# A residual layer with a low rank term: the bias moved ahead of group 1, three u and z buffers, and fewer first loads

## What was changed

The second x chunk and v of groups 0 to 3 come in one transfer, and so does W. cond and fc_bias are one array, laid out on the host, and it is the fourth load. VectorE computes the bias around the first chunk of group 1, and SyncE issues the bias rows of group 0 ahead of group 3's loads and those of groups 1 and 2 between and behind them. u_hi, u_lo_bias, z1_hl and z1_sel have three buffers, and the waits for their release name a group one earlier; VectorE writes the selector rows of the third. For the last group GpSimd splits v without a wait for x_lo, and ScalarE splits u ahead of the rounding of z1.

```diff
-PIECES = {"x0": (0, N), "x1": (N, N), "v": (X_LEN, V_LEN), "u": (X_LEN + V_LEN, U_LEN)}
+PIECES = {"x0": (0, N), "x1v": (N, N + V_LEN), "u": (X_LEN + V_LEN, U_LEN)}
 WARM_UP = 13
 LOOKAHEAD = 5
 YBUFS = 3
-
-
-def low_rank_layer(nc, packed, wT, cond, fc_bias, out):
+UBUFS = 3
+ZBUFS = 3
...
             def load_bias_rows(g):
                 for half in range(2):
                     at = QR + half * QB
-                    sp.dma_start(f32(flat(u_lo_bias[g % 2][at:at + QB, :, :])),
-                                 f32(bias_hl[QB * g:QB * (g + 1), half, :])).then_inc(bias_rows[g % 2], 16)
+                    sp.dma_start(f32(flat(u_lo_bias[g % UBUFS][at:at + QB, :, :])),
+                                 f32(bias_hl[QB * g:QB * (g + 1), half, :])).then_inc(bias_rows[g % UBUFS], 16)
 
             def store(g):
                 sp.wait_ge(added, g + 1)
                 sp.dma_start(out[g], x_of(g)).then_inc(stored, 16)
 
-            for c in range(C):
-                load_piece(0, f"x{c}")
-                sp.dma_start(w_raw[:, c, :], wT[:, c, :]).then_inc(w_landed[c], 16)
-            load_piece(0, "v")
+            load_piece(0, "x0")
+            sp.dma_start(w_raw[:, :, :], wT).then_inc(w_landed, 16)
+            load_piece(0, "x1v")
+            sp.dma_start(cond_fc[:, :], cond_fc_bias).then_inc(cond_landed, 16)
             for g in (1, 2):
-                for piece in ("x0", "x1", "v"):
+                for piece in ("x0", "x1v"):
                     load_piece(g, piece)
-            sp.dma_start(cond_sb[:, :], cond).then_inc(cond_landed, 16)
-            sp.dma_start(fc_sb[:, :], fc_bias[None, :].to_broadcast([G * QB, D])).then_inc(fc_landed, 16)
             for g in range(2):
                 load_piece(g, "u")
             sp.wait_ge(bias_lo_ready, 1)
-            for g in range(2):
-                load_bias_rows(g)
-            for piece in ("x0", "x1", "v"):
+            load_bias_rows(0)
+            for piece in ("x0", "x1v"):
                 load_piece(3, piece)
+            load_bias_rows(1)
             for g in (2, 3):
                 load_piece(g, "u")
+            load_bias_rows(2)
             for g in range(EARLY, LOOKAHEAD):
                 load(g)
 
             for g in range(G - 2):
                 if EARLY <= g + LOOKAHEAD < G:
                     load(g + LOOKAHEAD)
-                if g + 2 < G:
+                if g + UBUFS < G:
                     sp.wait_ge(y_done, g + 1)
-                    load_bias_rows(g + 2)
+                    load_bias_rows(g + UBUFS)
...
                 pool.wait_ge(v_hi_ready, g + 1)
-                if g >= EARLY:
+                if EARLY <= g < LAST:
...
             def round_z1(g):
                 act.wait_ge(z1_masked, g + 1)
-                if g >= 2:
-                    act.wait_ge(y_done, g - 1)
-                nc.scalar.copy(z1_hl[g % 2][0:QR, :], pz[g % 2][0:QR, :]).then_inc(z1_hi_ready, 1)
+                if g >= ZBUFS:
+                    act.wait_ge(y_done, g - ZBUFS + 1)
+                nc.scalar.copy(z1_hl[g % ZBUFS][0:QR, :], pz[g % 2][0:QR, :]).then_inc(z1_hi_ready, 1)
                 act.wait_ge(z1_hi_ready, g + 1)
-                nc.scalar.copy(z1_sel[g % 2][0:QR, :], f32(z1_hl[g % 2][0:QR, :])).then_inc(z1_sel_ready, 1)
+                nc.scalar.copy(z1_sel[g % ZBUFS][0:QR, :], f32(z1_hl[g % ZBUFS][0:QR, :])).then_inc(z1_sel_ready, 1)
...
             split_w(0)
+            split_w(1)
             split_x_chunk(0, 1)
-            split_w(1)
             split_v(0)
...
-            for g in range(4, LAST):
+            for g in range(4, LAST - 1):
                 split_x(g + 1)
                 split_v(g + 1)
                 gelu(g - 2)
                 split_u(g)
                 round_z1(g)
+            split_x(LAST)
+            split_v(LAST)
+            gelu(LAST - 3)
+            split_u(LAST - 1)
+            round_z1(LAST - 1)
+            split_u(LAST)
             round_z1(LAST)
             gelu(LAST - 2)
-            split_u(LAST)
             gelu(LAST - 1)
...
+            def selector_rows(s):
+                nc.vector.tensor_copy(
+                    z1_sel[s][QR:QR + BIAS_ROWS, :].rearrange("p (q b f) -> p q b f", q=NQ, f=F),
+                    row4[QR:QR + BIAS_ROWS, :].unsqueeze(1).unsqueeze(3).to_broadcast([BIAS_ROWS, NQ, QB, F])
+                ).then_inc(last_sel_rows, 1)
...
+            selector_rows(ZBUFS - 1)
             split_x_chunk(0, 1)
-            for c in range(C):
-                split_x_chunk(1, c)
+            dve.wait_ge(cond_landed, 16)
+            nc.vector.tensor_tensor(bias[:, :].rearrange("p (q d) -> p q d", q=NQ),
+                                    cond_fc[:, 0:NQ * D].rearrange("p (q d) -> p q d", q=NQ),
+                                    cond_fc[:, NQ * D:].unsqueeze(1).to_broadcast([G * QB, NQ, D]),
+                                    ALU.add).then_inc(bias_ready, 1)
+            dve.wait_ge(bias_ready, 1)
+            nc.vector.tensor_copy(bias_hl[:, 0, :], bias[:, :]).then_inc(bias_hi_ready, 1)
+            split_x_chunk(1, 0)
+            dve.wait_ge(bias_hi_ready, 1)
+            nc.vector.tensor_tensor(bias_hl[:, 1, :], bias[:, :], f32(bias_hl[:, 0, :]),
+                                    ALU.subtract).then_inc(bias_lo_ready, 1)
+            split_x_chunk(1, 1)
             dve.wait_ge(mask_ready, 1)
             mask_z1(0)
             split_x_chunk(2, 0)
-            dve.wait_ge(cond_landed, 16)
-            dve.wait_ge(fc_landed, 16)
-            nc.vector.tensor_tensor(bias[:, :].rearrange("p (q d) -> p q d", q=NQ),
-                                    cond_sb[:, :].rearrange("p (q d) -> p q d", q=NQ),
-                                    fc_sb[:, :].unsqueeze(1).to_broadcast([G * QB, NQ, D]),
-                                    ALU.add).then_inc(bias_ready, 1)
-            dve.wait_ge(bias_ready, 1)
-            nc.vector.tensor_copy(bias_hl[:, 0, :], bias[:, :]).then_inc(bias_hi_ready, 1)
-            dve.wait_ge(bias_hi_ready, 1)
-            nc.vector.tensor_tensor(bias_hl[:, 1, :], bias[:, :], f32(bias_hl[:, 0, :]),
-                                    ALU.subtract).then_inc(bias_lo_ready, 1)
             split_z1(0)
```

More of the change, by code:

```diff
@@ L29, with low_rank_layer @@
 YBUFS = 3
-def low_rank_layer(nc, packed, wT, cond, fc_bias, out):
+UBUFS = 3
+ZBUFS = 3
+def low_rank_layer(nc, packed, wT, cond_fc_bias, out):
     with ExitStack() as ctx:
@@ L49, in low_rank_layer @@
         v_hl = [sb(f"v_hl{s}", [P, C * NQ, 2, QR], F32R) for s in range(2)]
-        u_hi = [sb(f"u_hi{s}", [P, NQ, D], F32R) for s in range(2)]
-        u_lo_bias = [sb(f"u_lo_bias{s}", [P, NQ, D], F32R) for s in range(2)]
+        u_hi = [sb(f"u_hi{s}", [P, NQ, D], F32R) for s in range(UBUFS)]
+        u_lo_bias = [sb(f"u_lo_bias{s}", [P, NQ, D], F32R) for s in range(UBUFS)]
         z1_rest = [sb(f"z1_rest{s}", [P, N], F32) for s in range(2)]
[L53 to L57, removed]
+        z1_hl = [sb(f"z1_hl{s}", [P, N], F32R) for s in range(ZBUFS)]
+        z1_sel = [sb(f"z1_sel{s}", [P, N], F32R) for s in range(ZBUFS)]
+        cond_fc = sb("cond_fc", [G * QB, (NQ + 1) * D], F32)
         bias = sb("bias", [G * QB, NQ * D], F32)
@@ L72, in low_rank_layer @@
         landed = {g: sem(f"landed{g}") for g in range(EARLY, G)}
-        w_landed = [sem(f"w_landed{c}") for c in range(C)]
+        w_landed = sem("w_landed")
         cond_landed = sem("cond_landed")
-        fc_landed = sem("fc_landed")
-        bias_rows = [sem(f"bias_rows{s}") for s in range(2)]
+        bias_rows = [sem(f"bias_rows{s}") for s in range(UBUFS)]
         stored = sem("stored")
@@ L83, in low_rank_layer @@
         sel_rows = sem("sel_rows")
+        last_sel_rows = sem("last_sel_rows")
         bias_ready = sem("bias_ready")
@@ L236, in split_u @@
                 pool.wait_ge(u_hi_ready, g + 1)
-                nc.gpsimd.tensor_tensor(flat(u_lo_bias[g % 2][0:QR, :, :]), u_of(g)[0:QR, :],
-                                        flat(f32(u_hi[g % 2][0:QR, :, :])), ALU.subtract).then_inc(u_lo_ready, 1)
+                nc.gpsimd.tensor_tensor(flat(u_lo_bias[g % UBUFS][0:QR, :, :]), u_of(g)[0:QR, :],
+                                        flat(f32(u_hi[g % UBUFS][0:QR, :, :])), ALU.subtract).then_inc(u_lo_ready, 1)
             def split_x_last(g):
@@ L270, in split_w @@
             def split_w(c):
-                act.wait_ge(w_landed[c], 16)
+                act.wait_ge(w_landed, 16)
                 nc.scalar.copy(w_hi[:, c, :], w_raw[:, c, :]).then_inc(w_hi_ready, 1)
@@ L275, in split_v @@
                 if g < EARLY:
-                    act.wait_ge(early[g]["v"], 16)
+                    act.wait_ge(early[g]["x1v"], 16)
                 else:
@@ L284, in split_x_chunk @@
             def split_x_chunk(g, c):
-                act.wait_ge(early[g][f"x{c}"], 16)
+                act.wait_ge(early[g]["x1v" if c else "x0"], 16)
```

(34 more changed lines are left out.)

## The program it belongs to

```python
# x (128, 64, 256), u = v = fside (128, 256, 16), cond (128, 256), W (256, 256), fc_bias (256)
z1 = einsum('bfi,bir->bfr', x, v) / 256
z  = einsum('bfr,bor->bfo', z1, u) / 16
y  = einsum('bfi,oi->bfo', x, W) + fc_bias + z + cond[:, None, :]
return x + gelu(y)
```

## Baseline

| | before |
|---|---|
| median of 3 runs | 100.72 us (100.71 to 101.58) |
| profiled execution | 101.04 us, span 99.3 us |
| PE, DVE, ACT, POOL busy | 85%, 77%, 66%, 39% of the span |
| DVE, PE busy from 15 to 20 us | 3.37, 3.20 of 5 us |
| DVE, PE busy from 20 to 25 us | 1.29, 1.53 of 5 us |
| DVE, PE busy from 55 to 75 us | 19.42, 20.00 of 20 us |
| granted TensorE clock, 20 to 25 and 25 to 30 us | 0.50, 0.51 |
| DMA share of time, 15 to 20 us | 0.02 |

### Profiler output for the unedited kernel

The page is one execution under the profiler, slowest core; times in us unless marked ns, Lnnn a source line. Parts: engine busy times, 40 slices in busy tenths (PEclk is TensorE's granted clock), DMA queues, the critical chain, the costliest instruction groups (busy, mean ns, idle before and its releaser), DMA issues.

```text
span 99.3 us, 1442 instructions
## 1 busy us (share of the span) xinstructions
PE 84.0 (85%) x473; PEld 72.0 (73%) x473; DVE 76.2 (77%) x95; ACT 65.6 (66%) x106; POOL 39.1 (39%) x47
## 2 busy tenths in 40 slices
PE   5889996560599798799999999999999999599470
PEld 3556884550598586689898898989898989489360
DVE  3524689404746967999999999999999999975960
ACT  5146750027659089879797979788797979709640
POOL 5525593007501615625436270817254361700500
PEclk9999999955559999999999999999999999999997
DMA  2889900089999388097988989898989825050295
GB/s 48 256 264 371 226 24 0 13 262 340 372 373 304 162 252 336 30 338 316 289 320 268 374 294 313 330 331 349 315 324 298 365 83 214 7 218 7 91 374 172
DMA packets 7624, 23.89 MB, mean 241 GB/s; under 512 B 960, under 2 KB 2304, under 8 KB 7616
## 3 DMA queue, kind: packets, MB, share of 16 engines
q1 hardware_dynamic: 7616, 23.79, 68.6%
HBM read 15.14 MB, written 8.39 MB: 237 GB/s over the span
## 4 chain that ended last, share of the span: by engine, by line
DVE 56%; DMA 9%; ACT 9%; SPq 9%; PE 6%; issue 5%; POOL 1%; ACTq 0%; DVEq 0%; POOLq 0%
DVE x_lo L369 15%; DVE raw L374 14%; DVE pz L384 8%; DVE z_rest L391 8%; DVE z_hl L394 8%; DMA fc_sb<-fc_bias 6%; SPq L149 5%; DMA raw<-packed 4%; PE py L487 3%; SPq L158 3%; ACT z_hl L310 2%; ACT x_hi L297 2%; ACT py L317 2%; ACT u_hi L304 2%; DVE bias_hl L426 2%
## 5 line engine op out<-in xcount | busy, mean ns | idle before, releaser
L487 PE MATMUL py<-x_hi,w_hi 128*128 128x512 f32 (+1 forms) x68 | 25.6, 391 | 0.8 <-ACT w_hi L272 0.8
L232 POOL TENSOR_TENSOR v_hl<-raw,v_hl 128x256 fp32r<-128x256 f32 x16 | 12.4, 778 | 33.0 <-DVE x_lo L369 31.9
L487 PE MATMUL py<-x_lo,w_hi 128*128 128x512 f32 (+1 forms) x68 | 25.1, 384 | 0.0
L487 PE MATMUL py<-x_hi,w_lo 128*128 128x512 f32 (+1 forms) x68 | 24.7, 377 | 0.0
L237 POOL TENSOR_TENSOR u_lo_bias<-raw,u_hi 64x512 fp32r<-64x512 f32 x16 | 20.8, 1299 | 9.1 <-ACT u_hi L304 9.1
L478 PE MATMUL pz<-x_hi,v_hl 128*128 128x256 f32 x64 | 17.5, 302 | 2.2 <-POOL v_hl L232 2.1
L310 ACT CAST z_hl<-pz 64x512 fp32r<-64x512 f32 x16 | 9.3, 581 | 14.1 <-DVE pz L384 11.4
L374 DVE TENSOR_TENSOR raw<-py,raw 128x1024 f32<-128x1024 f32 x14 | 17.0, 1216 | 0.8 <-ACT py L317 0.7
L369 DVE TENSOR_TENSOR x_lo<-raw,x_hi 128x1024 fp32r<-128x1024 f32 x12 | 15.0, 1246 | 3.3 <-ACT x_hi L297 3.0
L478 PE MATMUL pz<-x_lo,v_hl 128*128 128x256 f32 x64 | 17.3, 299 | 0.0
L527 PE MATMUL py<-z_hl,u_hi 128*128 128x256 f32 x64 | 11.3, 296 | 6.6 <-DVE z_hl L394 4.9
(11 more groups left out here) (36 smaller groups left out, 85.3 us busy)
## 6 DMA issues: line engine op xcount, KB each, us to landing
raw<-packed SPq DMA_DIRECT2D x12, 896.0 KB, 7.1
outT<-raw SPq DMA_DIRECT2D x14, 512.0 KB, 3.6
raw<-packed SPq DMA_DIRECT2D x12, 256.0 KB, 4.8
raw<-packed SPq DMA_DIRECT2D x4, 128.0 KB, 4.8
u_lo_bias<-bias_hl SPq DMA_DIRECT2D x32, 8.0 KB
outT<-raw SPq DMA_DIRECT2D x2, 256.0 KB, 2.5
outT<-raw SPq DMA_DIRECT2D x4, 128.0 KB, 2.4
w_raw<-wT SPq DMA_DIRECT2D x2, 128.0 KB, 3.4
```

The lines of the kernel that those rows point to most:

```text
L232: nc.gpsimd.tensor_tensor(v_hl[g % 2][:, :, 1, :], v_of(g).rearrange("p (a r) -> p a r", r=QR), f32(v_hl[g % 2][:, :, 0, :]), ALU.subtract ...
L487: return nc.tensor.matmul(y, w[:, c, o * P:(o + 1) * P], x[g % 2][:, c, cols], start=(c, n) == (0, 0), stop=False, skip_group_check=True)
```

## Expected

The prediction took VectorE's full middle stretch as the bound, so time depends on when it begins and what follows: 100.7 - 5.2 - 2.5 = 93.0, plus 0.4 given back for TensorE, 93.4 us, range 91.4 to 96.2.

## On the chip

New time over old: 0.9365, so faster.

The changed kernel took 94.44 us (median of 4 runs, 94.12 to 94.85), the kernel before, with the runs beside these, 100.81. The ratio is 0.9365, with a 95% interval of 0.9303 to 0.9427. The profiled execution took 94.85 us, with a span of 93.1; before it was 101.04 and 99.3.

What follows compares the result with a forecast made beforehand.

Steps and rivals of the forecast that it cites:

- What bounds the kernel: Middle of the kernel: VectorE is the limit, busy 19.4 of 20 us from 55 to 75 us, 4.55 us a group.
- The start, forecast at -5.2 us: Up to group 3: earlier bias sends its loads out near 13.5 us, x_lo near 17.2, all following it: minus 5.2 us.
- a wait of some 2 us: Group 1: the bias chain delays its second x_lo about 2.5 us; TensorE waits some 2 us, which it can spare.
- W in one load: At the first matmuls: loading W in one transfer costs them about 0.5 us, off the path that sets the time.
- the three operations: Bias chain on VectorE: 3.5 us from 12.75 to 16.29 before, expected to end near 12.1 after the change.
- The end, forecast at -2.5 us: Last group: v_lo released early, minus 1.0 us, and waits for ACT and before the low rank matmuls gone, minus 1.5.
- 1.0 for the last v_lo: Group 15: v_lo no longer waits for x_lo, so its ranks start right behind x_lo: minus 1.0 us.
- 1.5 for ScalarE and the last u: Group 15: z1 rounding freed from group 13's last matmul, u split ahead of it: minus 1.5 us of waits.
- The 0.4 us held back for TensorE: Middle: 0.4 us given back because TensorE is nearly as full as VectorE and can't follow at once.
- The way that could have made the kernel slower: First 13 us: early bias starves TensorE, clock falls to 0.50, larger first transfers land late: 102 us; slower 0.04.

## Looking back

### Why the prediction was right at the start and wrong at the end

The main cause of the gain is SyncE's order: the loads of groups 3 and 4 stood behind its wait for the bias. The kernel before, with only these loads issued ahead of that wait and the bias as late as ever (ready at 16.8 us), took 96.43 us against 101.42, that is 5.0 us less. The kernel before with only the bias moved forward, so that the wait ends early, took 95.63 against 100.86, and the whole change 94.44 against 100.81. A late bias costs something by itself too, by way of the rows that group 0's last matmuls wait for: with the loads released and the bias late, the chain that ended last ran through those rows, and x_lo of group 4 (VectorE's subtraction that makes the low part of its x) started at 25.99 us against 24.73 in the changed kernel.

- **What bounds the kernel.** I said that VectorE is full from the middle on, 4.55 us for a group, so that the time is set by when this stretch begins and by what follows it. It held: x_lo of group 4, from which on both kernels keep the same steps, started 5.82 us earlier (24.73 instead of 30.55), and x_lo of group 15, with which it ends, 5.82 us earlier too (77.80 instead of 83.62).

- **The start, forecast at -5.2 us.** The way was right and the size somewhat small. The bias was ready at 11.0 us (forecast 12.1, before 16.3), group 3's loads went out at 12.43 (forecast 13.5, before 19.00), and its x_lo came at 16.37 (forecast 17.2, before 22.42). One step of the way was incomplete: I followed only group 3's loads. With these alone released, the kernel before took 99.51 us and VectorE stood 5.61 us for group 4, whose load still went out at 21.04; group 4's load then set the start of the full stretch. That both moved forward together is in the change, but not in my reasoning. In the changed kernel's profiled execution group 4's load landed at 23.55, 0.7 us after ScalarE was ready for it. In two kernels with the same code up to there x_lo of group 4 started at 24.00 and 23.54 instead of 24.73, so the start is worth 5.8 us in the profiled pair and up to 7.0 by these.

- **The side effects of the start.** I gave TensorE a wait of some 2 us at the second chunk of group 1; none came (busy 5.00 of 5 us from 5 to 10 and from 10 to 15 us). W in one load, forecast at 0.5 us for the first matmul, put it 0.38 us later (4.79 instead of 4.41), off the path as I said.

- **Why the bias ended earlier than forecast.** I took the three operations at the lengths of before, 3.5 us; they took 2.3. The last of them, a subtraction of 1.65 us before, took 0.67. Before, it had started at 14.64, while GpSimd split u from 14.29 to 15.75, and it ended 0.54 us behind that split. With the loads of group 3 released early it took 3.59 us, from 13.77 to 17.36, while GpSimd worked without a gap until 16.81; it ended 0.55 us behind GpSimd again. In the changed kernel it was GpSimd that was held: its v split, begun at 9.84 during VectorE's x_lo, took 1.76 us instead of 0.73 and ended 0.60 us behind the subtraction. In the Trainium skill, the page "SBUF — State Buffer" says under "SBUF: two separate sides" that VectorE and GpSimd share one port pair as an exclusive lock, that a VectorE operation with two SBUF inputs takes it against a GpSimd operation that reads SBUF, and that whoever starts second blocks fully for the whole instruction. The traces agree that one blocks fully: the second ended 0.54 to 0.60 us after the first let go. They differ on how long: the 3.59 us ran over the rest of one GpSimd operation and the whole of the next two.

- **The end, forecast at -2.5 us: this is the term that failed.** It brought about 0.4 us: 0.38 by the two profiled spans, and with the old end put back the changed kernel took 94.80 us, 0.36 more, which is less than the spread of the runs (94.12 to 94.85 and 94.26 to 94.86). The 2.5 was the sum of two waits seen on the chain, 1.0 for the last v_lo and 1.5 for ScalarE and the last u. The first brought nothing, the second came, and a cost that I had put at nothing took most of it back.
  - GpSimd's split of the last v was let go ahead of x_lo, but it then ran beside VectorE's x_lo and took 1.81 us instead of 0.73. It ended 0.58 us behind x_lo instead of 0.87, so of the 1.0 us only 0.3 came, and VectorE, which has its own row of work there, masked the last z1 4.55 us behind the start of that x_lo in both kernels: nothing of the 0.3 got through.
  - ScalarE's waits went as forecast: they account for the 1.58 us saved up to the last sum (11.76 instead of 13.34 us from the x_lo of group 15), 0.69 of it at the last rounding of z1, the rest at the last u.
  - Behind the last sum the end took 3.54 us instead of 2.34. The stores of groups 13, 14 and 15 are 1.5 MB, and the sums that release them now follow each other more closely: group 13's store goes out 3.06 us ahead of the end of the last sum instead of 3.94. SyncE's issues then ran late, and the last store was issued 0.90 us behind its sum instead of 0.03. That is 0.87 of the 1.20 us; the rest is a slower landing. With group 13's store left out, the last issue followed its sum in 0.03 us, that tail took 2.57 us and the kernel 93.12. I had taken the path of the last sum for the end of the kernel.

- **The 0.4 us held back for TensorE** wasn't needed: the stretch kept its 4.55 us a group. The way that could have made the kernel slower, a TensorE starved ahead of 13 us at a granted clock of 0.50 and first data landing late, didn't happen: the clock stayed at 1.00 from 0 to 35 us, and TensorE was busy throughout from 5 to 15 us. Before, the granted clock was 0.50 from 20 to 30 us (0.51 in its second half); the kernel with all loads ahead of the bias kept 0.50 from 20 to 25 us (0.90 from 25 to 30) and was still 5.0 us faster. What the low clock cost by itself no run shows; the chain that ended last had no matmul in it from 20 to 30 us before.

- **The rest.** Three buffers and merged loads are what lies between the bias alone (95.63 us) and the changed kernel with the old end (94.80), 0.8 us. The runs of the two don't overlap (95.08 to 96.36 and 94.26 to 94.86), so they brought something, but whether the 0.8 belongs to the buffers or the loads stays open: no kernel had one without the other.

The sum I gave, 93.4 us, missed 94.44 by 1.0: the end was 2.1 us short, the start 0.6 us better, and the 0.4 held back not used, which in sum is 1.1 us. That the miss is small is in part luck, for errors of both signs are in it.

### What to carry to other kernels

When a queue's engine waits for a computed value ahead of a small transfer, look at everything it issues behind that wait, not only at the next transfer. Here six loads behind one wait for the bias cost 5 us, and releasing only the first three moved the wait on by a group. At the end of a kernel, follow the chain through the issue and the landing of the last store: here a saving of 1.6 us on the compute engines pushed the stores together, and 1.0 to 1.2 us of it was lost behind the last sum.

### What the runs showed of the hardware

- An early release can be worth almost nothing when the operation released then runs beside one that holds it up: GpSimd's v split took 1.81 us beside VectorE's subtraction and 0.73 us behind it, and its end moved by only 0.3 us. In the other direction a VectorE subtraction that took 0.67 us in the changed kernel took 3.59 while GpSimd ran three operations in a row.
- The time from the last sum to the end of the span was 2.34 us before, 2.54 and 2.57 in the two kernels with less crowded stores, and 3.54 in the changed kernel. In the Trainium skill, "DMA: Bandwidth & Descriptors" gives under "Anatomy of one DMA — SWDGE (gpsimd) path" about 2.0 us as the fixed cost of a transfer that GpSimd issues, most of it the receipt of the last write. Here, for stores of 128 KB that SyncE issues, the least from issue to landing was 1.9 us with the data in it, which is near.
- A crowded queue of stores can show first in the engine that issues them: the same two issues took 0.64 us each with group 13's store ahead of them and 0.46 without it, and the last store was issued 0.90 or 0.03 us behind its sum.
- The same code reached x_lo of group 15 at 77.80, 77.05 and 76.61 us in three kernels that differ only behind that point (the changed one, without a store, with the old end), so a single span can't show a gain of less than about a microsecond.
